# Summing every second token tile with TensorE in the last stage of a Mamba-2 and mixture-of-experts layer

## The chip, the cores and the metric

The kernel runs on one core of a Trainium2 chip. The metric is the device time of one execution in microseconds (us); the median of the runs is given. Profiles are of one execution each. TensorE multiplies matrices into PSUM, VectorE and ScalarE work element by element, GpSimd issues the indirect transfers here, and SyncE (SP) issues most of the plain ones. Sixteen DMA engines move the data.

## The reference

x is 2048 tokens (4 sequences of 512) of 256 features, float32. The first layer is a state-space layer with a residual. The second is a mixture of experts on the normalised tokens: each token chooses 4 of 16 experts, and one shared expert serves all of them. Cut to what matters here:

```
routing_probs = softmax(x @ gate_w.T)
topk_w, topk_idx = top_k(routing_probs, 4)
topk_w = topk_w / topk_w.sum(-1)
combine = (one_hot(topk_idx, 16) * topk_w[..., None]).sum(1)
shared = silu_mul(x @ shared_gate_up.T) @ shared_down.T * sigmoid(x @ shared_gate_vec.T)
for each expert e:
    acc = acc + silu_mul(x @ w_gu[e].T) @ w_d[e].T * combine[:, e]
out = residual + shared + acc
```

For one token the last two lines are: its residual and shared part, plus four rows of expert results, each times its routing weight.

## The kernel before

The 2048 tokens are NT = 16 tiles of P = 128 tokens, one token to a partition; D = 256 is the width. `res[:, q, :]` holds tile q's residual, to which the shared expert's part has been added before the stage in question. The expert stage works through XT = 80 tiles of 128 slots sorted by expert: GpSimd gathers 128 rows (L669), TensorE makes two products through ScalarE and VectorE, ScalarE copies the result from PSUM to `y_sb` (L918), and GpSimd scatters its rows to `y_dram` in token order (L681), so that the four results of a token lie side by side there.

The last stage starts when the last expert tile has been scattered. The SP queue waits for that (L558), issues sixteen loads `yl[:, q, :]` of 512 KB, one for each token tile (L560), and then, in the order of the tiles, waits for tile q's sum and issues its store of 128 KB (L563). `yl` lies over memory that held expert weights, so nothing may be written there before the last expert product.

VectorE makes the sums. `join(q, j)` (L1267) computes res = yl[j] * wgt[j] + res for tile q and choice j, with `wgt` a column of per-partition weights. A tile needs four of them, each on the result of the one before, and waits on the semaphore `routing_steps` for it. The loop runs two joins of tile q - 1 and two of tile q by turns. All engines run on their own instruction lists and meet only at semaphores. TensorE, ScalarE and GpSimd have no work in this stage.

Of the kernel before, what the change touches and what calls it, by code (L numbers as in the profile page):

```python
# [28 lines left out]
ALU = mybir.AluOpType  # L29
ACT = mybir.ActivationFunctionType  # L30
AX = mybir.AxisListType
F32 = mybir.dt.float32
# [4 lines left out]
P = 128  # L37
L = 32
C = P // L
BATCH, SEQ, D = 4, 512, 256  # L40
GROUPS = SEQ // P
NT = BATCH * GROUPS
# [6 lines left out]
E, TOPK, EI, SI = 16, 4, 176, 704  # L49
EPS = 1e-5  # L50
XT = 80
# [54 lines left out]
def build(nc, x, w_small, w_bias, a_log, d_row, ob_row, cst_in, rcst_in, w_units, out):  # L106
    es = ExitStack()
    with es:
        def sem(name):
            return es.enter_context(nc.semaphore(name))  # L110

        def sb(name, shape, dt=F32, stack=None):
            return (stack or es).enter_context(nc.sbuf_tensor(name, shape, dt))

        cst = sb("cst", [P, NC])
        res = sb("res", [P, NT, D])
        rcst = sb("rcst", [P, NRC])
        xg = sb("xg", [P, XG, D])
        wgt = sb("wgt", [P, NT, TOPK])
# [12 lines left out]
        bank = [es.enter_context(nc.psum_tensor(f"bank{i}", [P, 512], F32)) for i in range(8)]  # L132
# [110 lines left out]

        fin = ExitStack()
        yl = sb("yl", [P, NT, TOPK * D], F32, fin)
        fin.close()


# [152 lines left out]
        e_down_made = sem("e_down_made")  # L401
        e_y_made = sem("e_y_made")
        scattered = [sem("scattered0"), sem("scattered1")]
        y_in = [sem(f"y_in{q}") for q in range(NT)]
        sum_made = sem("sum_made")
        pad_zeroed = sem("pad_zeroed")
        tile_steps = sem("tile_steps")

# [17 lines left out]
        def unit_width(u):  # L426

            return WC if u < SH - 1 else WU
# [38 lines left out]
        def adds(u):  # L467

            return 1 + C * u - max(0, u - (PAIRS - 2))
# [8 lines left out]
        def shared_rows(eng, k, par):  # L478

            eng.dma_start(xg[:, par, :], xn2_d.rearrange("(q p) d -> q p d", p=P)[k]).then_inc(rows_in[par], 16)  # L480
# [8 lines left out]
        @block.sync  # L489
        def _(sp):  # L490
            for g in range(GROUPS):
                sp.dma_start(res[:, g * BATCH:(g + 1) * BATCH, :], x_v[g]).then_inc(x_in[g], 16)
                if g == 0:
                    sp.dma_start(cst[:, :], cst_in).then_inc(consts_in, 16)
            sp.dma_start(rcst[:, :], rcst_in).then_inc(rconsts_in, 16)
            sp.wait_ge(pairs_made, 2)
            sp.dma_start(table_d.rearrange("(p t) o -> p (t o)", t=XT), init[:, :]).then_inc(table_cleared, 16)

            for step in range(-PAIRS, NT + 5):
                u = step + PAIRS  # L500
                if u < PAIRS:
                    sp.wait_ge(xdt_made, u + 1)
                    sp.dma_start(xdt_d[2 * u:2 * u + 2].rearrange("b p d -> p b d"),
                                 xdt[:, u % 2]).then_inc(xdt_stored[u % 2], 16)
                q = step
                if 0 <= q < NT:
                    u = q // 2
                    sp.wait_ge(xdt_stored[u % 2], 16 * (u // 2 + 1))
                    if q >= 2:
                        sp.wait_ge(scan_made, q - 1)  # L510
                    else:
                        sp.wait_ge(zeroed, 3)
                    for a in range(HQ):
                        src = xdt_d[q].rearrange("(c s) (a e) -> a s c e", c=C, a=HQ)[a]
                        sp.dma_start(xb[L * a:L * a + L, q % 2, :, a * N:(a + 1) * N], src).then_inc(xb_in[q % 2], 16)
                q = step - 5
                if step == 2 * BATCH + 2:

                    sp.wait_ge(scan_made, 2 * BATCH)
                    sp.wait_ge(states_ready, adds(PAIRS))  # L520
                    sp.wait_ge(daq_lo_made, PAIRS)
                    sp.wait_ge(xdt_stored[1], 16 * PAIRS // 2)
                    for u in range(SH):
                        n = unit_width(u)
                        sp.dma_start(raw[:, u * WC:u * WC + n], w_units[u, :, 0:n]).then_inc(raw_in, 16)
                if 0 <= q < NT:
                    sp.wait_ge(xn2_made, q + 1)
                    sp.dma_start(xn2_d[q * P:(q + 1) * P, :], xn2[:, q % 2, :]).then_inc(xn2_stored[q % 2], 16)
                if q == NT - 2:
                    for k in range(2):  # L530
                        shared_rows(sp, k, k)
            def load_unit(n, par):

                sp.dma_start(stage_w[:, par, :], w_units[n + SH]).then_inc(unit_in[par], 16)


            sp.wait_ge(scan_made, NT)
            load_unit(0, 0)
            load_unit(1, 1)
            with sp.Fori(0, (E - SH) // 2) as i:  # L540
                for j in range(2):
                    k = 2 * i + j + 2
                    sp.wait_ge(unit_lo_made, k - 1)
                    load_unit(k, j)

            sp.dma_start(stage_d, w_units[SH + E - 2, :, WU:WC]).then_inc(last_in[0], 16)
            sp.dma_start(place23[:, 1, 1, WU:WC], w_units[SH + E - 1, :, WU:WC]).then_inc(last_in[1], 16)
            sp.wait_ge(table_written, 16 * NT * TOPK)
            sp.dma_start(tab[:, :], table_d.rearrange("(p t) o -> p (t o)", t=XT)).then_inc(table_in, 16)
            sp.wait_ge(s_up_made, 4 * NT)  # L550
            for i in range(2):
                sp.dma_start(place23[:, i, 1, 0:WU], w_units[SH + E - 2 + i, :, 0:WU]).then_inc(last_in[2 + i], 16)


            y_v = y_d[0:ROWS, :].rearrange("(q p j) d -> q p (j d)", p=P, j=TOPK)
            sp.wait_ge(e_down_made, XT)
            for i in range(2):
                sp.wait_ge(scattered[i], 16 * XT // 2)  # L558
            for q in range(NT):
                sp.dma_start(yl[:, q, :], y_v[q]).then_inc(y_in[q], 16)  # L560
            for q in range(NT):
                sp.wait_ge(sum_made, q + 1)
                sp.dma_start(out_v[q // BATCH, q % BATCH], res[:, q, :]).then_inc(out_stored[q % 2], 16)  # L563
            for i in range(2):
                sp.wait_ge(out_stored[i], 16 * NT // 2)
# [119 lines left out]
        def _(act):  # L685
# [228 lines left out]
            def e_result(k, par, uses):  # L914
                act.wait_ge(e_down_made, k + 1)
                if not isinstance(uses, int) or uses >= 1:
                    act.wait_ge(scattered[par], 16 * uses)
                nc.scalar.copy(y_sb[:, par, :], bank[7][:, 0:D]).then_inc(e_y_made, 1)  # L918
# [19 lines left out]
            for k in (XT - 2, XT - 1):  # L938
                e_result(k, k % 2, k // 2)

        @block.vector
        def _(dve):
            dve.wait_ge(w1_hi_made, 1)
# [269 lines left out]
            def last_low(i):  # L1213
                place, cols, src, _, _ = LAST[i]
                dve.wait_ge(unit_hi_made, E - SH + 1 + i)
                nc.vector.tensor_tensor(wu[:, place, 1, cols], src, wu[:, place, 0, cols], ALU.subtract).then_inc(unit_lo_made, 1)
# [48 lines left out]
            def join(q, j):  # L1265
                dve.wait_ge(y_in[q], 16) if j == 0 else dve.wait_ge(routing_steps, summed[q])
                ins = nc.vector.scalar_tensor_tensor(out=res[:, q, :], in0=yl[:, q, j * D:(j + 1) * D],  # L1267
                                                     scalar=wgt[:, q, j:j + 1], in1=res[:, q, :],
                                                     op0=ALU.mult, op1=ALU.add)
                if j == TOPK - 1:  # L1270
                    ins.then_inc(sum_made, 1)
                else:
                    ins.then_inc(routing_steps, 1)
                    nr[0] += 1
                    summed[q] = nr[0]


            for q in range(NT + 1):
                for j in range(TOPK // 2):
                    if q >= 1:  # L1280
                        join(q - 1, TOPK // 2 + j)
                    if q < NT:
                        join(q, j)

        @block.tensor
        def _(pe):
# [308 lines left out]
                e_down(rounds * XG + j, j % 2, e[j])  # L1595


# [47 lines left out]
```

## Time and profile before

| | us |
|---|---|
| median of 3 runs | 591.12 |
| lowest and highest run | 589.24, 591.27 |
| span of the profiled execution | 592.5 |
| VectorE busy in the span | 378.9 |
| TensorE busy in the span | 466.6 |
| ScalarE busy in the span | 261.6 |
| last stage, from the end of the last scatter to the end | 34.1 |

No time is listed for the profiled execution beside its span; the span, which is counted from the first instruction to the last, is 1.4 us above the median of the runs. The busy times are averages over stages that differ: in the last stage only VectorE and the DMA engines work. Times in the rows below are microseconds from the start of the span unless they are marked otherwise.

### The profile page before, as it was taken

How to read it: one execution, taken by the hardware profiler on the slowest of the kernel's cores; microseconds unless marked ns; L12 is line 12 of the kernel's file. 1: busy time of each engine (PE TensorE's matmuls, PEld its weight loads, DVE VectorE, ACT ScalarE, POOL GpSimd, SP SyncE). 2: the span in 40 equal slices, each digit the busy share in tenths (PEclk: the TensorE clock that was granted, in tenths of full speed). 3: DMA queues.
4: the chain of work that ended last, by engine and by line, in shares of the span. 5: the costliest groups of instructions: out<-in, count | busy, mean ns of one | idle time of the engine just before them, and what ended most of it. 6: DMA issues, size and time to landing. Idle time of an engine off the chain costs nothing.

```text
span 592.5 us, 13116 instructions
## 1 busy us (share of the span) xinstructions
PE 466.6 (79%) x3996; PEld 394.7 (67%) x3997; DVE 378.9 (64%) x892; ACT 261.6 (44%) x804; POOL 367.5 (62%) x382
## 2 busy tenths in 40 slices
PE   0788767977869577999999759999999999999400
PEld 0667534645546366999999748888888888888300
DVE  5966798999999888566665534344434443444198
ACT  2489981323225242454443425455444545455200
POOL 3345699768553302777777856777777777777300
PEclk9999886779689679999999869999999999999755
DMA  7011111011511040333442122333333333323396
GB/s 239 1 37 37 38 49 25 20 34 40 197 28 46 20 138 18 103 103 102 112 134 90 50 63 81 106 101 102 100 104 105 98 101 102 106 97 106 126 410 218
DMA packets 37348, 56.15 MB, mean 95 GB/s; under 512 B 16192, under 2 KB 27072, under 8 KB 37312
## 3 DMA queue, kind: packets, MB, share of 16 engines
q1 hardware_dynamic: 24448, 32.15, 16.1%
q0 software_dynamic: 9728, 21.02, 11.2%
q10 hardware_dynamic: 3136, 2.53, 1.5%
q8 instruction: 20, 0.33, 0.2%
q14 instruction: 16, 0.13, 0.1%
HBM read 38.82 MB, written 16.85 MB: 94 GB/s over the span
## 4 chain that ended last, share of the span: by engine, by line
POOL 40%; DVE 20%; issue 15%; PE 7%; DMA 2%; ACT 1%; SPq 0%; POOLq 0%; DVEq 0%; ACTq 0%
POOL y_dram L681 12%; POOL xg L669 12%; POOL table_dram L639 12%; DVE res L1267 4%; DVE mm L1031 4%; PE bank L454 3%; DVE tmp_s L1017 2%; POOL em L654 1%; DVE rsb L952 1%; DVE yab L950 1%; DMA yl<-y_dram 1%; POOL ef L655 1%; DVE t L1038 1%; DMA xg<-xn_dram,tok 1%; PE bank L1367 1%
## 5 line engine op out<-in xcount | busy, mean ns | idle before, releaser
L454 PE MATMUL bank<-wu,th_hi 88*128 (+2 forms) x672 | 161.8, 311 | 9.9 <-DVE th_lo L1185 5.9
L454 PEld LDWEIGHTS bank<-wu,th_hi 88*128 88x128 f32 (+1 forms) x672 | 115.6, 193 | 17.9 <-issue 8.7
L454 PE MATMUL bank<-wu,tx_hi 128*128 128x352 f32 (+1 forms) x416 | 115.2, 338 | 3.5 <-DVE th_lo L1243 1.6
L639 POOL DMA_INDIRECT table_dram<-pair,slot_i x64 | 68.5, 1070 | 54.6 <-DVE slot_i L1172 35.4
L454 PE MATMUL bank<-wu,th_lo 88*128 (+2 forms) x336 | 99.6, 296 | 0.0
L681 POOL DMA_INDIRECT y_dram<-y_sb,tab x80 | 79.1, 989 | 31.7 <-issue 22.3
L1237 DVE TENSOR_TENSOR act_h<-act_s,bank 128x176 f32<-128x176 f32 x80 | 27.1, 338 | 107.9 <-ACT act_s L906 79.8
L669 POOL DMA_INDIRECT xg<-xn_dram,tok x80 | 77.7, 971 | 25.4 <-issue 24.4
L454 PEld LDWEIGHTS bank<-wu,tx_hi 128*128 128x128 f32 x416 | 75.9, 193 | 7.7 <-issue 6.8
L454 PE MATMUL bank<-wu,tx_lo 128*128 128x352 f32 (+1 forms) x208 | 68.1, 327 | 0.0
L454 PEld LDWEIGHTS bank<-wu,th_lo 88*128 88x128 f32 (+1 forms) x336 | 64.8, 193 | 0.0
L906 ACT ACTIVATE act_s<-bank 128x176 f32<-128x176 f32 x80 | 25.4, 317 | 62.9 <-PE bank L454 62.9
L1532 PE MATMUL bank<-cst,xg 128*128 128x128 f32 x160 | 34.2, 297 | 12.7 <-DMA xg<-xn_dram,tok 9.5
L918 ACT COPY y_sb<-bank 128x256 f32<-128x256 f32 x80 | 29.8, 372 | 31.7 <-PE bank L454 30.7
L484 POOL TENSOR_TENSOR rr_hi<-daq_hi,cst 128x1024 fp32r<-128x1024 f32 x16 | 31.8, 1988 | 19.3 <-PE bank L1367 19.3
L454 PEld LDWEIGHTS bank<-wu,tx_lo 128*128 128x128 f32 x208 | 40.5, 195 | 0.0
L1532 PEld LDWEIGHTS bank<-cst,xg 128*128 128x128 f32 x160 | 17.8, 144 | 27.0 <-issue 23.5
L1267 DVE SCALAR_TENSOR_TENSOR res<-yl,wgt,res 128x256 f32<-128x256 f32 x64 | 27.1, 481 | 9.8 <-DMA yl<-y_dram 9.2
L1230 DVE TENSOR_TENSOR th_lo<-bank,th_hi 88x256 fp32r<-88x256 f32 x80 | 32.7, 409 | 1.0 <-ACT th_hi L900 1.0
L1548 PE MATMUL bank<-cst,act_h 128*88 128x128 f32 x160 | 30.6, 273 | 0.3 <-DVE th_lo L1230 0.3
L900 ACT CAST th_hi<-bank 88x256 fp32r<-88x256 f32 x80 | 29.9, 373 | 0.2 <-PE bank L1548 0.2
L1031 DVE TENSOR_TENSOR mm<-ex,gp 128x1024 f32<-128x1024 f32 x16 | 28.6, 1791 | 0.0
(184 smaller groups left out, 977.0 us busy)
## 6 DMA issues: line engine op xcount, KB each, us to landing
stage_w<-in_w_units SPq DMA_DIRECT2D x14, 608.0 KB
yl<-y_dram SPq DMA_DIRECT2D x16, 512.0 KB, 10.1
res<-in_x SPq DMA_DIRECT2D x4, 512.0 KB, 9.3
xdt_dram<-xdt SPq DMA_DIRECT2D x8, 256.0 KB, 2.2
xb<-xdt_dram SPq DMA_DIRECT2D x64, 32.0 KB, 1.8
xn_dram<-xn SPq DMA_DIRECT2D x16, 128.0 KB, 1.7
out<-res SPq DMA_DIRECT2D x16, 128.0 KB, 6.7
raw<-in_w_units SPq DMA_DIRECT2D x3, 608.0 KB, 4.8
```

The source lines that it names most:

```text
L454: last = nc.tensor.matmul(out_ap, a, b, start=(i == 0), stop=(i == n - 1))
L484: return eng.tensor_tensor(part[:, q % 2], of[:, q].rearrange("p c a -> p (c a)").unsqueeze(2).to_broadcast([P, C * HG, L]), const("tri"). ...
L639: pool.indirect_dma_start(out=table_d, out_offset=bass.IndirectOffsetOnAxis(ap=slot_i[:, i:i + 1], axis=0), in_=pair[:, i:i + 1], in_offse ...
L669: pool.indirect_dma_start(out=xg[:, k % XG, :], out_offset=None, in_=xn2_d, in_offset=bass.IndirectOffsetOnAxis(ap=tok[:, k:k + 1], axis=0 ...
L681: pool.indirect_dma_start(out=y_d, out_offset=bass.IndirectOffsetOnAxis(ap=tab[:, k - 2:k - 1], axis=0), in_=y_sb[:, k % 2, :], in_offset= ...
L900: nc.scalar.copy(et_hi[par].rearrange("p c t -> p (c t)"), bank[5][0:EK, 0:2 * P]).then_inc(e_th_hi_made, 1)
L918: nc.scalar.copy(y_sb[:, par, :], bank[7][:, 0:D]).then_inc(e_y_made, 1)
L1031: nc.vector.tensor_tensor(mm[:, q % 2].rearrange("p (c a) l -> p c a l", c=C), ex[:, q % 2].rearrange("p (c a) l -> p c a l", c=C), g4.uns ...
L1230: nc.vector.tensor_tensor(et_lo[par].rearrange("p c t -> p (c t)"), bank[5][0:EK, 0:2 * P], et_hi[par].rearrange("p c t -> p (c t)"), ALU. ...
L1267: ins = nc.vector.scalar_tensor_tensor(out=res[:, q, :], in0=yl[:, q, j * D:(j + 1) * D], scalar=wgt[:, q, j:j + 1], in1=res[:, q, :], op0 ...
L1532: last = nc.tensor.transpose(bank[0][:, c * P:(c + 1) * P], xg[:, slot, c * P:(c + 1) * P], ident)
L1548: last = nc.tensor.transpose(bank[5][0:EK, c * P:(c + 1) * P], act_h[:, (2 * par + c) * EK:(2 * par + c + 1) * EK], ident)
```

## The change

The even token tiles (0, 2, ..., 14) are summed by TensorE, the odd ones by VectorE as before.

- ScalarE, behind its last copy, makes 32 matrices `diag[:, n, j, :]` of 128x128, four for each even tile 2n: the identity times the column `wgt[:, 2n, j]`. `diag` is 16 KB a partition behind `yl` in the same memory.
- TensorE multiplies each with the 128x256 rows `yl[:, 2n, j]` and accumulates the four products in one of four PSUM banks, in float32. Both operands are plain float32.
- VectorE adds the PSUM tile to `res[:, 2n, :]`. Its order becomes: two joins of tile 2n + 1, the add of tile 2n, two more joins of tile 2n + 1.
- SP waits on `pe_sum_added` for the even tiles and on `sum_made` for the odd ones. The order of loads and stores stays.

```
-                sp.wait_ge(sum_made, q + 1)
+                if q % 2 == 0:
+                    sp.wait_ge(pe_sum_added, q // 2 + 1)
+                else:
+                    sp.wait_ge(sum_made, q // 2 + 1)

+            act.wait_ge(e_down_made, XT)
+            for n in range(NT // 2):
+                for j in range(TOPK):
+                    i = nc.scalar.activation(diag[:, n, j, :], const("ident"), ACT.Identity, scale=wgt[:, 2 * n, j:j + 1])
+                i.then_inc(diags_made, 1)

-            for q in range(NT + 1):
-                for j in range(TOPK // 2):
-                    if q >= 1:
-                        join(q - 1, TOPK // 2 + j)
-                    if q < NT:
-                        join(q, j)
+            for n in range(NT // 2):
+                join(2 * n + 1, 0)
+                join(2 * n + 1, 1)
+                dve.wait_ge(pe_summed, n + 1)
+                nc.vector.tensor_tensor(res[:, 2 * n, :], bank[1 + n % 4][:, 0:D], res[:, 2 * n, :], ALU.add).then_inc(pe_sum_added, 1)
+                join(2 * n + 1, 2)
+                join(2 * n + 1, 3)

+            for n in range(NT // 2):
+                pe.wait_ge(diags_made, n + 1)
+                pe.wait_ge(y_in[2 * n], 16)
+                if n >= 4:
+                    pe.wait_ge(pe_sum_added, n - 3)
+                for j in range(TOPK):
+                    last = nc.tensor.matmul(bank[1 + n % 4][:, 0:D], diag[:, n, j, :], yl[:, 2 * n, j * D:(j + 1) * D],
+                                            start=(j == 0), stop=(j == TOPK - 1))
+                last.then_inc(pe_summed, 1)
```

## Rows read from the trace of the kernel before

**Rows 1.** Head of the page.

```profile
span 592.5 us, 13116 instructions
```

**Rows 2.** Stretches: PE, PEld, DVE, ACT, POOL busy; PEclk, DMA share, GB/s.

```profile
556.00:562.00 6.00, 0.00 (x0) 0.00 (x0) 0.00 (x0) 0.00 (x0) 0.90 (x1) 0.50 0.50 175
...
570.00:575.00 5.00, 0.00 (x0) 0.00 (x0) 4.89 (x13) 0.00 (x0) 0.00 (x0) 0.50 1.03 417
...
580.00:585.00 5.00, 0.00 (x0) 0.00 (x0) 4.89 (x13) 0.00 (x0) 0.00 (x0) 0.50 1.03 364
585.00:592.50 7.50, 0.00 (x0) 0.00 (x0) 5.25 (x13) 0.00 (x0) 0.00 (x0) 0.50 0.23 81
```

**Rows 3.** The chain that ended last: start, duration, what.

```profile
559.28 6.56 DMA yl<-y_dram
...
568.88 1.68 DVE res L1267 x4
...
570.59 1.68 DVE res L1267 x4
...
589.38 0.50 DVE res L1267
...
589.90 0.48 DVE res L1267
```

**Rows 4.** The tile `yl`: all uses (min/median/max ns), then the load of tile 14.

```profile
L1267 DVE SCALAR_TENSOR_TENSOR res<-yl,wgt,res x64: 477/480/485, 562.3 to 589.9; 128x256 f32<-128x256 f32 x64
L560 SPq DMA_DIRECT2D yl<-y_dram x16: 326/438/1058, 558.4 to 566.8; - x16
...
DMA to landing us min/median/max: 3.7/10.1/16.3
...
L560 SPq DMA_DIRECT2D yl<-y_dram x1: 665/665/665, 566.1 to 566.1; - x1
...
DMA to landing us min/median/max: 15.8/15.8/15.8
```

**Rows 5.** The tile `res`: all sixteen stores, then the one issued at 585.6.

```profile
L563 SPq DMA_DIRECT2D out<-res x16: 332/383/2896, 567.9 to 590.4; - x16
...
DMA to landing us min/median/max: 1.7/6.7/14.0
...
L563 SPq DMA_DIRECT2D out<-res x1: 332/332/332, 585.6 to 585.6; - x1
...
DMA to landing us min/median/max: 2.1/2.1/2.1
```

**Rows 6.** Groups by form: count, busy us, mean ns, idle before.

```profile
L1055 DVE TENSOR_TENSOR res<-bank,res 128x256 f32<-128x256 f32 x16 | 6.7, 418 | 0.1
...
L761 ACT ACTIVATE dch<-bank 128x128 f32<-128x128 f32 x8 | 2.3, 283 | 0.0
...
L733 ACT ACTIVATE sp_l<-sp_e,ones_col 128x64 f32<-128x64 f32 x8 | 2.8, 348 | 0.3
...
L729 ACT ACTIVATE sp_e<-na 128x64 f32<-128x64 f32 x8 | 2.1, 266 | 0.1
```

**Rows 7.** Timeline of TensorE at half clock (150, 92 us) and full clock (181 us).

```profile
150.56 1.93 PE L1415 MATMUL bank<-w,yt 128*128 128x256 f32 x4
...
181.76 1.03 PE L1415 MATMUL bank<-w,yt 128*128 128x256 f32 x4
...
92.57 1.22 PE L1388 MATMUL bank<-xn,cst 128*128 128x256 f32 x2
```

**Rows 8.** Stretches in which the TensorE clock rises, holds or falls.

```profile
217.00:220.00 3.00, 3.00 (x11) 3.00 (x12) 2.47 (x22) 2.00 (x3) 0.00 (x0) 0.50 0.84 332
220.00:221.00 1.00, 1.00 (x6) 1.00 (x5) 0.97 (x2) 0.24 (x1) 0.00 (x0) 0.64 0.05 7
...
150.00:159.00 9.00, 8.92 (x93) 6.15 (x94) 8.26 (x19) 2.60 (x9) 3.54 (x2) 0.50 0.76 263
...
72.00:79.00 7.00, 4.77 (x42) 3.38 (x42) 6.72 (x12) 6.46 (x30) 6.71 (x9) 1.00 0.12 39
...
208.00:213.00 5.00, 2.76 (x18) 2.06 (x16) 3.65 (x16) 2.37 (x12) 0.00 (x0) 1.00 0.26 81
213.00:214.00 1.00, 0.72 (x5) 0.61 (x6) 0.88 (x5) 0.28 (x2) 0.00 (x0) 0.94 0.37 122
```

More of the change, by code:

```diff
@@ L245, in build @@
         yl = sb("yl", [P, NT, TOPK * D], F32, fin)
+        diag = sb("diag", [P, NT // 2, TOPK, P], F32, fin)
         fin.close()
@@ L405, in build @@
         sum_made = sem("sum_made")
+        diags_made = sem("diags_made")
+        pe_summed = sem("pe_summed")
+        pe_sum_added = sem("pe_sum_added")
         pad_zeroed = sem("pad_zeroed")
```

## The prediction

> **What bounds the kernel now.** The order of reading is: the page's head, then the stretches of the tail, then the chain that ended last, then the transfers. The span is 592.5 us [rows 1], and the change touches only what comes after the last expert tile. The stretch view shows TensorE and ScalarE idle from 556 on, VectorE busy 4.89 us of 5 and the 16 DMA engines full until 585; after that the DMA share is 0.23 and VectorE is what is left [rows 2]. The chain says the same: the loads of `yl` hold it until 565.8, when tile 2 lands, and from there on it is the adds of L1267, to 590.38 [rows 3].
>
> Three clocks run in this tail. (a) Loads: 16 issues, the first at 558.4 and landing after 3.7 us, the last at 566.8 and landing after 16.3; tile 14 goes out at 566.1 and takes 15.8. So tile 0 is there at 562.1, tile 14 at 581.9, tile 15 at 583.1 [rows 4]: 21.0 us for 15 tiles, 1.4 a tile or 2.8 a pair. (b) VectorE: 64 adds, each 480 ns by its record [rows 4]. Four of them, two tiles interleaved, stand in the chain with 1.68 us, and the next such group starts 1.71 later: 0.43 from start to start when neighbours are independent. The last two, both of tile 15, start at 589.38 and 589.90: 0.52 when one needs the other [rows 3]. A tile costs 1.71 us against 1.4 of loading, so VectorE falls behind and ends 590.4 - 583.1 = 7.3 us after the last load. (c) Stores: the first, issued at 567.9, queues behind the loads and takes 14.0 us, the one issued at 585.6 takes 2.1, and the last, issued at 590.4, takes 1.7 and lands at 592.1 [rows 5]. What ends the kernel is therefore VectorE's 64 adds, then one store.
>
> **The change part by part.**
>
> *Removed from VectorE.* The 32 adds of the even tiles. The odd tiles keep 32. They are no longer interleaved with a second tile: steps 0 to 1 and 2 to 3 depend on each other (0.52 each), while the TensorE sum's add stands between 1 and 2.
>
> *Added to VectorE.* Eight adds of a PSUM tile to `res`, 128x256 f32. L1055 is the same form and takes 418 ns [rows 6]; from start to start I take 0.43, as for L1267. A pair now costs 0.52 + 0.43 + 0.43 + 0.52 + 0.43 = 2.33 us, against 2 x 1.71 = 3.42 now, and against 2.8 us in which a pair is loaded. Eight pairs are 18.6 us in place of 27.4. VectorE then waits for loads.
>
> *Added to ScalarE.* 32 ACTIVATEs of 128x128 with a per-partition scale. No row has that form. Below: 283 ns, the 128x128 ACTIVATE of L761. Above: 283 + (348 - 266) = 365 ns, since an added per-partition operand is the main difference between L733 and L729 at one size (the functions differ too) [rows 6]. I take the upper, 1.46 us a tile. ScalarE is free by 556 [rows 2], so tile 0's four matrices are ready at 557.5, and tile 14's at 556 + 8 x 1.46 = 567.7. They are needed at 562.1 and 581.9. What hides them is the scatter's landing and the loads; a microsecond more would still be hidden. If that cover were gone, the first tile would wait 1.5 us. Nothing is queued on ScalarE behind them. Value on the path: 0.
>
> *Added to TensorE.* Four accumulating f32 matmuls, 128x128 by 128x256, a tile. The nearest form is L1415, two such matmuls a tile, recorded as four MATMULs, two for each. At the full clock the four records take 1.03 us with a last one of 0.38: (1.03 - 0.38) / 3 = 0.217 from start to start. At half clock it is (1.93 - 0.63) / 3 = 0.433 [rows 7]. A tile here is eight records: 8 x 0.217 = 1.74 us at the full clock and 8 x 0.43 = 3.45 us at half, plus about 0.2 until the last result is out. VectorE needs a tile each 2.8 us, so the full clock suffices and half doesn't. The upper bound is L1388's single matmul, whose two records lie 1.22 - 0.63 = 0.59 apart at half clock, weight load included: 4.7 us a tile [rows 7]. Eight in a row without a wait are nearer to L1415.
>
> *The clock.* TensorE starts this at 0.50, 1.2 GHz: it is idle from 556 to 562 [rows 2]. Elsewhere it climbed to 2.4 GHz in the fourth microsecond of unbroken work (from 217 on), and, with many small matmuls among it, not within nine (150 to 159) [rows 8]. With 3.45 us a tile at half clock against 2.8 of loading, TensorE has no gap from 565.9 on, so the rise comes somewhere between 566 and 571.5. Taken late, at 571.5: tile 0 is summed at 565.8, tile 2 at 569.5, tile 4 by 572.2, tile 6 by 573.9, tile 8 (loaded near 573.5) by 575.6, and from there it only waits for loads. VectorE finishes a pair 0.43 + 0.52 + 0.48 us after TensorE's sum or 2.33 us after its last pair, whichever is later: 567.2, 570.9, 573.6, 575.9, 578.3, 580.6 and 582.9. The early lag is worked off just before the last pair.
>
> Once TensorE waits for loads, it works 1.74 us of each 2.8. From 72 to 79 it worked 4.77 of 7 us in pieces and stayed at 1.00; from 208 to 213 it worked 2.76 of 5 and in the next microsecond the clock fell [rows 8]. So a pattern of short bursts and gaps went both ways, and I give the fall a chance (rival 1), less than its absence, because the gaps here are about a microsecond each and the clock starts them high. The Trainium skill ("TensorE: Matmul & The Clock Gate", HAM oscillation) tells of a kernel whose bursts were shorter than the DMA waits behind them and ran at the lower clock each time. This case's trace has both outcomes, 1.00 kept from 72 to 79 and lost after 213. By that rule alone TensorE would stay low, as in rival 2.
>
> *The last pair.* Tile 14 lands at 581.9 and is summed by 583.9. Tile 15 lands at 583.1: its step 0 starts at 583.15, step 1 at 583.67, the PSUM add at 584.1, steps 2 and 3 at 584.5 and 585.0, end 585.5. That is 4.9 us before 590.4.
>
> *Stores.* Their order is the same and SP only waits on other semaphores. But by 585.6 all sixteen are issued, where before it was thirteen (0 to 12, at one each 1.71 us back from 590.4). If the queue is idle enough, the last lands as the one issued at 585.6 did: 587.7. If each extra store costs the 0.36 us that 131 KB (128x256 f32) take at the 364 GB/s of 580 to 585 [rows 2], it lands at 588.8. A share of 0.23 after 585 says that it is idle enough, 1.0 before 585 that it is not; I take 588.2. The saving is 592.1 - 588.2 = 3.9 us, with ends of 3.3 and 4.4. That the loads land as before rests on stores queueing behind them. The skill ("DMA: Bandwidth & Descriptors", Queues, rings and completion order) says that an engine takes one queue's descriptors in ring order but completes them in no fixed order; the store that landed at 567.9 + 14.0 = 581.9, ahead of tile 15's load, agrees [rows 4, 5].
>
> **The sum.** Profiled span 592.5 - 3.9 = 588.6. That execution is 1.4 us above the median of 591.12, so against the median: 587.2. A change below 0.5%, 2.96 us, can't be told from none here, so "faster" begins at 588.2.
>
> **Rivals.**
> 1. *The clock comes late or falls back, so that the last tile is summed at 1.2 GHz.* Tile 14 is done at 581.9 + 3.65 = 585.5 instead of 583.9, VectorE's PSUM add ends at 586.0 and the rest at 587.0; the last store, 1.7 to 2.1 us, lands near 588.9. Saving 3.2, or 2.4 with a backlog from the tile before: 587.9 to 588.7. For it: the fall after 213. Against: the stretch 72 to 79 [rows 8].
> 2. *The clock never rises.* TensorE is then the bound: the last landing is 562.5 (tile 0's landing and a short wait for tile 2) + 8x + 0.2 (the last result out) + 0.43 (the PSUM add) + 1.0 (steps 2 and 3) + 1.75 (issue and store) = 565.9 + 8x, with x the time of a tile. At x = 3.45 that is 593.5, 1.4 later than 592.1, so 592.5 against the median, no change that can be told. Against: TensorE is without a gap, which has raised the clock within four microseconds from 217 on [rows 8].
> 3. *The slower side: half clock and the weight loads not hidden*, as in L1388 at half clock [rows 7]. x = 4.7 gives 603.5, 11.4 later: 602.5. It decides from x = 3.65, where the loss is 3 us. Against: L1415 shows the loads hidden within four records.
> 4. *The last stores don't finish earlier*, because the DMA queue and not VectorE ends the kernel: with the backlog costing double the 1.1 us above, 589.9, a saving of 2.2: 588.9. Against: the DMA share after 585 [rows 2].
>
> **Numbers.** Forecast 0.62 (own range 586.3 to 588.4; nine tenths of it below 588.2), rival 1 0.20 (half below), rival 2 0.09, rival 3 0.04, rival 4 0.05. Faster: 0.56 + 0.10 = 0.66. Slower: 0.04 and a hundredth for a slow variant of rival 2, 0.05. The rest, 0.29, is the same. The range leaves out rivals 2 and 3 and a little below: 585.6 to 590.0.
>
> **What would show it.** In the profile after: L1267 with 32 adds, the new PSUM add x8 at about 0.42 us; matmul records of the tail 0.43 apart at first and 0.22 apart after some 4 to 9 us, with PEclk at 1.00 in the stretches from about 571; TensorE waiting for `yl` loads, not they for it; VectorE's largest wait on the `yl` loads; the last add's end near 585.5 and the last load at 583. I am wrong if VectorE waits for the matmuls in the second half of the tail, if the last load lands later than 583.5, or if stores issued near 585 take over 3.5 us.

## The result and the profile after

The changed kernel is faster: a ratio of 0.9905 to the kernel before, with a 95% interval from 0.9881 to 0.9929, which is 5.6 us (4.2 to 7.0) of 591. The medians are 585.82 and 591.19 us, 20 runs each. The forecast was 587.2, 3.9 us less; 0.9905 of the 591.12 it was made against is 585.5, a tenth of a microsecond below the range of 585.6 to 590.0. The direction and the mechanism were right and the gain was sized too small.

The profiled execution has a span of 582.5 us. First the stretches of its last stage, with the columns of [rows 2]: busy us of TensorE, its weight load, VectorE, ScalarE and GpSimd, then clock, DMA share and GB/s.

```profile
555.00:557.00 2.00, 0.45 (x1) 0.48 (x2) 0.00 (x0) 2.00 (x8) 0.00 (x0) 0.50 1.01 371
557.00:560.00 3.00, 3.00 (x8) 2.04 (x7) 0.97 (x2) 2.82 (x10) 0.00 (x0) 0.50 0.96 329
560.00:561.00 1.00, 1.00 (x5) 0.72 (x5) 0.69 (x2) 0.00 (x0) 0.00 (x0) 0.94 1.06 422
561.00:577.00 16.00, 12.47 (x53) 9.23 (x52) 13.88 (x33) 0.00 (x0) 0.00 (x0) 1.00 1.03 407
...
580.00:585.00 5.00, 0.00 (x0) 0.00 (x0) 0.00 (x0) 0.00 (x0) 0.00 (x0) 0.56 0.25 83
```

TensorE starts at half clock, is at the full one from 560 on and keeps it to the end, in bursts, while the DMA engines are full. VectorE is no longer busy without a break. The chain that ended last shows what took its place; it is the answer to [rows 3]:

```profile
561.04 15.66 DMA yl<-y_dram
576.73 0.49 DVE res L1281
577.25 0.48 DVE res L1281
577.73 0.33 DVE res L1296
578.07 0.40 DVE res L1281
578.49 0.48 DVE res L1281
```

The last load now holds the chain until 576.7, and only five VectorE instructions stand behind it. The waits of the stage name the same:

```profile
DVE res L1281 <- DMA yl<-y_dram: 11.3, 7, 9.6
PE bank L1619 <- DMA yl<-y_dram: 7.7, 3, 6.5
...
DVE res L1296 <- PE bank L1619: 1.3, 1, 1.3
```

VectorE waits for `yl` seven times and for a TensorE sum once, for tile 0's. The uses of `diag` and of `yl` and the last store give the terms (forms and counts as in [rows 4, 5]):

```profile
L1619 PE MATMUL bank<-yl,diag x64: 379/379/764, 556.6 to 577.1; 128*128 128x256 f32 x64
L952 ACT ACTIVATE diag<-cst,wgt x32: 388/392/403, 550.4 to 559.4; 128x128 f32<-128x128 f32 x32
...
L564 SPq DMA_DIRECT2D yl<-y_dram x16: 327/456/1051, 553.3 to 561.0; - x16
DMA to landing us min/median/max: 3.2/10.0/15.7
...
L570 SPq DMA_DIRECT2D out<-res x1: 333/333/333, 579.0 to 579.0; - x1
DMA to landing us min/median/max: 3.0/3.0/3.0
```

The last store is issued at 579.0 and lands after 3.0 us, at 582.0; in [rows 5] the last one took 1.7. It now lies behind others in the queue.

Since the executions differ ahead of this stage, I count from the issue of the first `yl` load (553.25 here, 558.44 in the kernel before) to the end of the span and call that the last stage: 34.1 us before, 29.2 after. The trace thus shows 4.9 us of the gain in the stage that was changed, and the rest of its shorter span, 5.2 us, ahead of it.

### The profile page after: what moved, and what is told of

It is laid out like the page before. It is cut to its first block, busy times and chain, and to the rows that moved or that the text cites. A ratio compares the mean times of both kernels' runs of the same rounds, so it can differ in the third digit from the quotient of the medians.

```text
span 582.5 us, 13260 instructions
## 1 busy us (share of the span) xinstructions
PE 483.6 (83%) x4060; PEld 406.3 (70%) x4061; DVE 364.4 (63%) x868; ACT 271.3 (47%) x836; POOL 368.7 (63%) x382
## 4 chain that ended last, share of the span: by engine, by line
POOL 41%; DVE 17%; issue 16%; PE 5%; DMA 4%; SPq 1%; ACT 1%; POOLq 0%; DVEq 0%; ACTq 0%
POOL y_dram L688 12%; POOL xg L676 12%; POOL table_dram L646 12%; DVE mm L1045 4%; PE bank L458 3%; DMA yl<-y_dram 3%; DVE yab L964 2%; DVE tmp_s L1031 2%; POOL em L661 2%; SPq L564 1%; DVE t L1052 1%; DVE stat6b L1071 1%; POOL ef L662 1%; DVE res L1069 1%; DMA xg<-xn_dram,tok 1%
## 5 line engine op out<-in xcount | busy, mean ns | idle before, releaser
L688 POOL DMA_INDIRECT y_dram<-y_sb,tab x80 | 79.1, 989 | 31.4 <-issue 22.6
L925 ACT COPY y_sb<-bank 128x256 f32<-128x256 f32 x80 | 29.8, 373 | 31.7 <-PE bank L458 31.1
L488 POOL TENSOR_TENSOR rr_hi<-daq_hi,cst 128x1024 fp32r<-128x1024 f32 x16 | 30.7, 1920 | 18.8 <-PE bank L1382 18.8
L1031 DVE TENSOR_TENSOR tmp_s<-state,dch 128x256 f32<-128x256 f32 x30 | 29.2, 972 | 3.8 <-PE bank L1367 3.0
L1563 PE MATMUL bank<-cst,act_h 128*88 128x128 f32 x160 | 30.6, 273 | 0.3 <-DVE th_lo L1244 0.3
L907 ACT CAST th_hi<-bank 88x256 fp32r<-88x256 f32 x80 | 29.8, 373 | 0.3 <-PE bank L1563 0.3
L488 POOL TENSOR_TENSOR rr_lo<-daq_lo,cst 128x1024 fp32r<-128x1024 f32 x12 | 27.4, 2281 | 0.0
```

The lines of the kernel that those rows point to most:

```text
L488: return eng.tensor_tensor(part[:, q % 2], of[:, q].rearrange("p c a -> p (c a)").unsqueeze(2).to_broadcast([P, C * HG, L]), const("tri"). ...
L688: pool.indirect_dma_start(out=y_d, out_offset=bass.IndirectOffsetOnAxis(ap=tab[:, k - 2:k - 1], axis=0), in_=y_sb[:, k % 2, :], in_offset= ...
L907: nc.scalar.copy(et_hi[par].rearrange("p c t -> p (c t)"), bank[5][0:EK, 0:2 * P]).then_inc(e_th_hi_made, 1)
L1031: nc.vector.tensor_tensor(by_head(tmp_s[:, :]), by_head(state[:, g, i, c]), dch[:, u % 4, c].unsqueeze(2).to_broadcast([P, H, HD]), ALU.mu ...
L1563: last = nc.tensor.transpose(bank[5][0:EK, c * P:(c + 1) * P], act_h[:, (2 * par + c) * EK:(2 * par + c + 1) * EK], ident)
```

## The experiments

Fourteen traces, with the two of the comparison. "Last tile", "last add" and "last store" are in us from the issue of the first load: when tile 15's load landed, when VectorE's last add ended, when the last store landed. The last column counts from the start of the span. A dash stands where there is none.

| kernel | last tile | last add | last store | last stage | first load issued at |
|---|---|---|---|---|---|
| before | 24.7 | 31.9 | 33.7 | 34.1 | 558.4 |
| before_again | 23.5 | 31.5 | 33.2 | 33.7 | 554.1 |
| unused_te_sums | 23.0 | 31.4 | 33.1 | 33.5 | 557.9 |
| after | 23.5 | 25.7 | 28.8 | 29.2 | 553.3 |
| after_again | 24.0 | 26.3 | 29.5 | 30.0 | 551.7 |
| after_third | 23.5 | 25.8 | 29.1 | 29.5 | 561.0 |
| half_adds | 23.8 | 25.9 | 29.2 | 29.6 | 554.8 |
| no_adds | 23.1 | - | 28.6 | 29.1 | 559.2 |
| two_tiles | 23.6 | 31.3 | 33.1 | 33.5 | 554.8 |
| four_tiles | 23.0 | 28.3 | 30.0 | 30.5 | 559.9 |
| te_twice | 25.2 | 35.8 | 37.5 | 38.0 | 553.3 |
| two_queues | 23.6 | 26.9 | 28.9 | 29.4 | 555.4 |
| half_stores | 23.3 | 25.7 | 27.2 | 27.7 | 552.8 |
| stores_act | 26.7 | 28.9 | 30.7 | 31.1 | 559.1 |

**The changed kernel again, and the kernel before again.** No edit.

> The changed kernel once more, for the spread of the last stage. Of the 5.6 us that it gained in the runs, its trace shows 4.8 in the last stage (34.1 to 29.3 us from the last scatter to the end of the span). Theory A, the last stage alone: again 4.5 to 5.5 us faster than before, last stage 29.3 us within 0.7, loads of yl 1.28 us apart. Theory B, part of the gain was chance in that one trace (tile 15 loaded 20.2 us behind tile 0, in the kernel before 21.0): a last stage of 30 us or more and a gain of 3.9.

Measured: ratio 0.9932 (0.9893 to 0.9971), last stage 30.0 us. The gain of these runs is 4.0 us and the stage is at the upper edge of theory A, so these figures are theory B's as much: part of the first gain was not the change's. Its last load came earlier than that of [rows 4] all the same (24.0 us, not 24.7).

> The kernel before once more, for a second trace of its last stage and for its spread against itself: ratio 1.00 within 0.4%. Theory A: last stage 33.6 to 34.1 us as in the two traces with 64 adds so far, while what comes ahead of it varies by some us from trace to trace (551.7 to 559.9 us up to the first load in nine traces). Theory B, the 34.1 was a slow one: under 33.3.

Measured: ratio to the kernel before, of which it is a copy, 0.9973 (0.9931 to 1.0015), last stage 33.7 us. So two sets of runs of one kernel can differ by 0.3%, within their interval, and the stage is the same.

> The changed kernel a third time, to place its gain between the 3.9 us forecast and the 5.6 of the first comparison. Theory A, the gain is the last stage alone, 34 - 29.6: ratio 0.9926, 4.4 us. Theory H, the change also speeds the stages ahead of it: ratio below 0.990.

Measured: ratio 0.9918 (0.9879 to 0.9958), last stage 29.5 us. The three ratios of the same pair are 0.9905, 0.9932 and 0.9918, in the mean 4.8 us. The stage says 33.8 - 29.6 = 4.2 from three traces with 64 adds and three of the changed kernel. Theory H finds no support, since the first load of the third trace was issued at 561.0, later than in any other; the ratio alone does not exclude it, since its interval reaches below 0.990.

Where the spread ahead of the stage comes from can be seen in two traces of the changed kernel, after_third and after_again in this order. First the sixteen products `mm` of the state-space stage, then the stretch from 150 to 192 us:

```profile
L1045 DVE TENSOR_TENSOR mm<-ex,gp x16: 1218/1226/3840, 83.0 to 192.2; 128x1024 f32<-128x1024 f32 x16
150.00:192.00 42.00, 35.23 (x541) 24.41 (x542) 39.80 (x95) 16.19 (x47) 20.17 (x12) 0.81 0.31 95
```

```profile
L1045 DVE TENSOR_TENSOR mm<-ex,gp x16: 1218/1226/2366, 82.9 to 185.7; 128x1024 f32<-128x1024 f32 x16
150.00:192.00 42.00, 32.48 (x610) 21.71 (x608) 39.91 (x93) 17.31 (x49) 25.41 (x14) 0.93 0.28 90
```

The same code starts its last `mm` 6.5 us apart, at a mean granted clock of 0.81 against 0.93. Some two thirds of the 9.3 us between their first loads is there by 192. All fourteen traces sort the same way: the six with a mean clock of 0.91 to 0.93 from 150 to 192 issue the first load at 551.7 to 554.8 us, the eight with 0.80 to 0.86 at 554.8 to 561.0, and the kernel before and the changed kernel are in both groups. In the first comparison the profiled execution of the kernel before was of the second group and that of the changed kernel of the first, so the 5.2 us ahead of the stage need not be the change's. That the clock is the cause was not tried; it goes with the times.

**Only VectorE's part: the even tiles' adds left out.** The stores of the even tiles then wait for their load alone; that edit is not shown below.

```
-            for q in range(NT + 1):
-                ...
+            for n in range(NT // 2):
+                for j in range(TOPK):
+                    join(2 * n + 1, j)
```

> The kernel before with the 32 adds of the even tiles left out (their stores send out the residual and the shared part alone); ScalarE and TensorE do nothing in the last stage. Theory A, the change gains because VectorE stops being the bound and the DMA queue takes over: as fast as the changed kernel, within 0.7 us, last stage 29 us. Rival C, TensorE's or ScalarE's work costs something on the path: 1 us or more faster than the changed kernel.

Measured: ratio 0.9927 (0.9892 to 0.9962), median 586.35 beside 585.83 for the changed kernel on the same chip; last stage 29.6 us. As theory A had it: taking 32 adds off VectorE gives the whole gain, and the work of ScalarE and TensorE costs nothing that is seen (last store at 29.2 us, in the changed kernel's three traces at 29.1 in the mean).

**No adds at all.**

> The kernel before with all 64 adds left out; a store waits only for its tile's load. Theory A, loads and stores (10.5 MB) fill the DMA queue to the end in the changed kernel: 0.3 to 0.8 us faster than the changed kernel, last stage 28.5 to 29. Rival D, the changed kernel still ends by VectorE's 2.25 us behind the last load and the store behind it: 2 us or more faster than the changed kernel, last stage 27.

Measured: last stage 29.1 us, 0.1 above theory A's 28.5 to 29; rival D's 27 is not what the trace shows. By the medians it is a miss for both theories, which had it faster than the changed kernel: ratio 0.995 (0.9911 to 0.9989), median 587.98, 2.2 us above the changed kernel's, with intervals that overlap. I go by the stage, where the edit is; its first load was issued late, at 559.2. With nothing to add, the last tile's load lands at 23.1 and the last store at 28.6, in the changed kernel's three traces at 23.5 to 24.0 and 28.8 to 29.5. All adds together now cost about half a microsecond.

**All adds on VectorE and the TensorE sums too, unused.**

> The changed kernel's matrices and matmuls are made, but nobody reads the TensorE sums; VectorE does all 64 adds interleaved, as in the kernel before. Theory A: the time of the kernel before within 0.5 us, since ScalarE and TensorE are idle there. Rival C, they slow the loads or VectorE: 1 us or more slower than before.

Measured: ratio 0.9982 (0.9949 to 1.0015), last stage 33.5 us. Theory A; rival C is gone from this side too.

**How many tiles TensorE must take.** `two_tiles` and `four_tiles` move tiles 0 and 8, or 0, 4, 8 and 12; VectorE's own tiles are interleaved as before.

```
+            own = [q for q in range(NT) if q % 4]
+            for i in range(len(own) + 1):
+                for j in range(TOPK // 2):
+                    if i >= 1:
+                        join(own[i - 1], TOPK // 2 + j)
+                    if i < len(own):
+                        join(own[i], j)
+                if i < len(own) and own[i] % 4 == 1:
+                    ...
```

> The changed kernel, but TensorE sums tiles 0 and 8 only; VectorE sums the other fourteen, interleaved as in the kernel before. Theory A, VectorE is the bound until the DMA queue takes over at a last stage of 29.1 us: each tile moved saves 1.71 - 0.43 us of VectorE, so the last stage is 33.9 - 2 x 1.28 = 31.3 us. Theory E, the gain is in proportion to the tiles moved (4.3 us for eight): 32.8 us.

Measured: 0.9991 (0.9955 to 1.0027), last stage 33.5 us, a miss for theory A by 2.2 us and for theory E by 0.7.

> TensorE sums tiles 0, 4, 8 and 12. Theory A: 33.9 - 4 x 1.28 = 28.8 us by VectorE, below the DMA queue's 29.1, so the last stage is 29.1 to 30.0, as with eight tiles. Theory E: 31.7 us.

Measured: 0.9935 (0.9894 to 0.9975), last stage 30.5 us, half a microsecond beyond theory A's span and 1.2 under theory E. The timeline of two_tiles shows what the sum had left out:

```profile
558.61 3.75 PE L1623 MATMUL bank<-yl,diag 128*128 128x256 f32 x8 [6.99 <-DMA yl<-y_dram]
559.78 1.00 DVE L1281 SCALAR_TENSOR_TENSOR res<-yl,wgt,res 128x256 f32<-128x256 f32 x2 [10.35 <-DMA yl<-y_dram]
562.40 0.42 DVE L1302 TENSOR_TENSOR res<-bank,res 128x256 f32<-128x256 f32 x1 [1.61 <-PE bank L1623]
562.75 11.91 DVE L1281 SCALAR_TENSOR_TENSOR res<-yl,wgt,res 128x256 f32<-128x256 f32 x28
```

VectorE stands still for 1.61 us until tile 0's sum, made at half clock, is there, and in this order nothing else may go ahead. Where VectorE is the bound, that is never made up: from the 31.9 us at which the adds ended before, 2 x 1.28 less and 1.6 more is 31.0 (measured 31.3), and with four tiles 28.4 (measured 28.3). The sum is rough: VectorE also begins later, with tile 1 at 4.97 us after the first issue and not with tile 0 at 3.83, and against that it no longer waits 0.36 us for tile 2, and a moved tile saves 0.1 more than 1.28, since the PSUM add takes less than 0.43. With eight tiles the pair has slack and the wait is absorbed. The four-tile trace also shows the clock going up for one burst of TensorE (573.88 to 575.84) and, behind a wait of 3.2 us, down again:

```profile
572.00:574.00 2.00, 0.63 (x3) 0.16 (x2) 2.00 (x7) 0.00 (x0) 0.00 (x0) 0.72 1.03 414
574.00:579.00 5.00, 1.84 (x9) 1.32 (x9) 4.93 (x14) 0.00 (x0) 0.00 (x0) 1.00 1.02 408
579.00:583.00 4.00, 2.83 (x8) 1.82 (x8) 3.93 (x10) 0.00 (x0) 0.00 (x0) 0.62 1.03 378
```

**TensorE made the bound.** Each sum is made twice over.

```
-                for j in range(TOPK):
+                for j in list(range(TOPK)) * 2:
```

> The changed kernel with each TensorE sum made twice over in its bank (sixteen records a tile, the second four matmuls start the bank anew), which stands for a tile at half clock. The prediction's formula for a bound TensorE: sixteen records take 3.6 us a tile at 0.227 us each, and the first 3.6 us run at half clock: the sums end 30.8 us after the first load has landed, the last stage is 3.4 + 30.8 + 0.2 + 0.43 + 1.0 + 1.75 = 37.6 us, 8 us longer than with the change and 3.7 longer than before it. If VectorE or the loads still set the end: under 31 us.

Measured: ratio 1.0051 (1.0032 to 1.0069), last stage 38.0 us (37.6 expected).

```profile
557.10 30.58 PE L1619 MATMUL bank<-yl,diag 128*128 128x256 f32 x128 [7.05 <-DMA yl<-y_dram]
...
563.55 0.42 DVE L1296 TENSOR_TENSOR res<-bank,res 128x256 f32<-128x256 f32 x1 [4.28 <-PE bank L1619]
...
567.00 0.42 DVE L1296 TENSOR_TENSOR res<-bank,res 128x256 f32<-128x256 f32 x1 [1.20 <-PE bank L1619]
```

The sums last 30.6 us (30.8 expected), 3.45 us from tile to tile, and VectorE waits for each of them. This is the prediction's formula for a bound TensorE at x = 3.45, the value of a tile at half clock, and it bears the formula out: the last store lands 37.5 - 33.3 = 4.2 us later than before (33.3 is the mean of the three traces with 64 adds). Of that, 30.6 - 8 x 3.45 = 3.0 us is the first tile, most of which ran at half clock on top of being made twice; the rest, 1.2, is what rival 2 had put at 1.4.

**The transfers.** Three edits of the changed kernel.

```
two_queues:    act.dma_start(yl[:, q, :], y_v[q]).then_inc(y_in[q], 16)      # odd q, ahead of the matrices
half_stores:   sp.dma_start(out_v[q // BATCH, q % BATCH][:, 0:D // 2], res[:, q, 0:D // 2])...
stores_act:    act.dma_start(out_v[q // BATCH, q % BATCH], res[:, q, :])...     # behind the matrices; waits as SP's did
```

> The changed kernel, the loads of the odd tiles issued from ScalarE's queue ahead of its matrices, the even ones from SP's. In all traces so far 16 loads of 512 KB land 1.27 us apart but for a gap of 1.8 to 2.4 us between tiles 1 and 2. Theory F, the single issuing queue opens that gap: it closes, and the last stage is about 1 us shorter, 28.5. Theory G, the DMA engines and the memory set the pace: 29.5 us, no change.

Measured: 0.993 (0.9911 to 0.9949), last stage 29.4 us, no change: theory G. SP's eight loads landed 4.7 to 23.4 us after the first issue, 2.6 us apart but for 3.0 between the first two and 3.0 between the last two. So the gap at the start shrank to 0.4 us over the pace, the first load came 1 us later, and the last as before. The end of this run is reached another way: tiles 14 and 15 land together, VectorE waits 0.61 us for tile 14's sum and ends 3.3 us behind the last load, and the last store takes 2.0 us.

> The changed kernel, but each store writes only the left 128 of the 256 columns (64 KB in place of 128 KB; the right half of the output is not written). Theory A, the changed kernel's end is set by the bytes in the DMA queue: 1 MB less at 380 GB/s is 2.8 us less, but VectorE's last add, 2.3 us behind the last load, and a store of 1.7 take over, so the last stage goes from 29.6 to about 28.1 us. Rival, the stores behind the last load cost latency and not bandwidth: 29.6 us, no change.

Measured: 0.9843 (0.977 to 0.9915), last stage 27.7 us; its last store took 1.5 us, that is without a queue ahead of it. So the bytes of the stores set the changed kernel's end, as theory A had it (28.1 us), and not the number of stores.

> The changed kernel with the sixteen stores issued from ScalarE's queue, behind its matrices, while SP issues the loads. All stores landed behind the loads so far. Theory A, 10.5 MB through 16 DMA engines: early stores land within a few us, the last load lands up to 4 us later, the end stays, 29.1 to 30.5 us. Rival, the order behind the loads costs time of its own: under 28.7 us.

Measured: 0.9946 (0.9902 to 0.999), last stage 31.1 us, beyond theory A's 30.5. Its transfers, `yl` loads first:

```profile
L564 SPq DMA_DIRECT2D yl<-y_dram x16: 326/448/1133, 559.1 to 567.3; - x16
DMA to landing us min/median/max: 3.8/10.6/18.5
```

```profile
L953 ACTq DMA_DIRECT2D out<-res x16: 338/338/383, 567.3 to 588.1; - x16
...
DMA to landing us min/median/max: 1.7/7.0/9.2
```

On a queue of their own the stores no longer wait for all the loads (9.2 us at most, not 14.6), though none took the few us that theory A gave the early ones: the first took 6.4. The last load lands at 567.3 + 18.5 = 585.8, 26.7 us after the first issue and about 3 later than in the changed kernel. VectorE's last adds and a store come behind that, so the end comes later although the bytes are the same. That stores queue behind the loads is worth 1.5 us here. The Trainium skill ("DMA: Bandwidth & Descriptors", Queues, rings and completion order) says that a DMA engine takes the descriptors of one queue in ring order, and takes turns between the queues that have work. These numbers agree: the first store landed 14.6 us after its issue, with the last load, from one queue, and from the second queue 6.4 us after it, ahead of eight of the sixteen loads.

## Why the prediction came out as it did

**What bounds the kernel: right.** VectorE's 64 adds, then one store. half_adds removes half of them, puts nothing in their place and has the whole gain.

**VectorE after: right, a little dear.** A pair was put at 2.33 us. It takes 2.17: in the changed kernel the PSUM add at 560.31 and the four joins behind it are followed by the next PSUM add at 562.48, with no wait between. The terms that were off are the PSUM add, 0.34 us from its start to the next, and an add that needs no neighbour, 0.40, both put at 0.43, which was the mean of a group of four; an add that needs the one before takes 0.52, as said. VectorE waits for loads, as said.

**ScalarE: right in effect.** 392 ns each by the record, beyond the upper bound of 365, but 9.45 us for 32, 0.295 from start to start; all are made by 559.8, and tile 0's long before its load. No table load is in the trace.

**TensorE and the clock: right.** 1.97 us a tile from first record to last result (1.74 + 0.2 forecast); the timeline of after for the last even tile:

```profile
575.52 1.59 PEld L1619 LDWEIGHTS bank<-yl,diag 128*128 128x128 f32 x8 [0.95 <-issue]
575.55 1.97 PE L1619 MATMUL bank<-yl,diag 128*128 128x256 f32 x8 [0.58 <-issue]
```

The clock rose at about 560.1, 3.5 us after the first matmul at 556.6, just ahead of the 566 to 571.5 that was forecast from a start at 562.2. Over the eight traces in which TensorE sums eight tiles the rise came 3.0 us (unused_te_sums) to 6.1 us (half_stores) after the first matmul, in unbroken work each time, and the last stage does not show the difference. The clock did not fall back although TensorE idled 0.6 us before each tile from tile 4 on, nor in stores_act with 1.2 us. Rivals 1, 2 and 3 did not come about. The rule of the Trainium skill ("TensorE: Matmul & The Clock Gate", HAM oscillation) is one for bursts shorter than the waits behind them. So the prediction's "by that rule alone TensorE would stay low" did not follow even from its own 1.74 us of work in 2.8; here a burst of 1.97 us has a wait of 0.6. In four_tiles, where a burst of 1.97 us had a wait of 3.2 behind it, the clock did fall, which agrees.

**The last pair: right from the load on.** The last add ended 2.4 us after the last load in the forecast and 2.3 in the three traces.

**What failed: "tile 15 lands at 583.1", 24.7 us after the first issue, carried over to the changed kernel.** Of the twelve traces in which SP issues all sixteen loads with the stores behind them, ten have 23.0 to 24.0 us. The one that the prediction was read from has 24.7, with a hole of 2.0 us between tiles 13 and 14, and te_twice has 25.2, with one of 2.8; why such a hole opens was not settled. The "1.4 a tile or 2.8 a pair" was a mean that took in the holes: nearly all loads come 1.28 us apart, 2.6 a pair. In the kernel before, VectorE was 7.3 us behind and the lateness cost nothing. In the changed kernel the same landing is what the end hangs on, and it came 1.0 us earlier in the mean of three traces, 1.2 in the first. A part went the other way: the last store was put at 2.7 us after the last add and takes 3.1 to 3.3. Together the last store lands at 29.1 in the mean of three traces, not at 29.8; and the kernel before's at 33.3 in the mean, not at 33.7. That makes the gain of the stage 4.2 us, not 3.9. In the two traces of the first comparison it is 4.9, and the whole us between that and the forecast is the changed kernel's: tile 15 came 1.21 us earlier than forecast, VectorE was 0.13 quicker behind it, and the store took 0.36 longer.

**What is left of the 5.6.** Some 1.4 us, more than the 0.3 that the stage explains, and its cause stays open. The interval of the first comparison begins at 4.2, two more comparisons gave 4.0 and 4.9 (the mean of the three leaves 0.6), and a copy of the kernel before differs from it by 0.3%, 1.6 us. The first load is issued anywhere from 551.7 to 561.0 us, whatever the kernel. I take it for scatter of the stages ahead, where the clock differs from execution to execution; a real gain there is not excluded by these intervals, but no trace shows one. The forecast's range had nothing for this scatter below 585.6: it was built from the terms of the last stage, and the median of three runs that it was laid against varies by more than the tenth of a microsecond that it missed by.

**Rival 4 was half true.** The DMA queue does end the changed kernel (no_adds is only 0.5 us shorter, half_stores 1.9), but it lets go at 28.6 us and not at 31.5. The forecast's own sign for it, stores near the end that take over 3.5 us, is absent from the first trace (3.4 and 3.0 us for the last two) and there in the other two (3.8 and 3.6 us for the last but one).

## What to carry to other kernels

When a change takes away the bound, the next bound is a number that had slack until then, and one trace may show it on a bad day: read it in several, or give it its own spread. Before moving more work off an engine, find the floor by leaving all of that work out; here it stood 0.5 us under the changed kernel, and half of the moved tiles gave nearly four fifths of the stage's gain (3.3 of 4.2 us). Moving work to a second engine in a fixed order adds a wait at the start that only slack pays for. And where loads are what others wait for, letting the stores queue behind them can pay: here it was worth 1.5 us.

## What was not expected of the hardware

- ScalarE's ACTIVATE with a per-partition scale, 128x128 from SBUF: 392 ns by the record, 295 ns from start to start in a row of 32 (the changed kernel).
- In all traces with one queue but four_tiles the second and third of the 512 KB loads land 1.7 to 2.4 us apart, and nearly all others 1.28 (four_tiles: 1.28 there too); with two queues the gap shrinks to 0.4 us over the pace, and the first load lands after 4.7 us in place of 3.2 to 3.8.
- With the loads outstanding, SP needs 2.9 us to issue the second store and 1.05 to 1.1 us for each of the next five or six, in place of 0.33, in the kernel before and after alike.
- Giving 2.1 MB of stores a queue of their own delayed the last of 8.4 MB of loads by about 3 us.
